# All drive products by GpSimd, four states side by side; convolution folded into the projection

## What was changed

The drive products all go to GpSimd. One product is now one channel group times four states, with the four states' values adjacent for each token (`pwb` and `pbrow` are [128, 448, 4]), 1792 elements where a product had 896, and there are three product buffers and two row buffers. VectorE's multiply-and-sum reads and writes one state of it, a step of 16 bytes between elements, in place. The B rows are turned by TensorE (`bT`), copied, and written to memory in that order by four transfers. The projection and the convolution become one accumulation of eight matmuls per channel group, with weights `w_in` times the tap, made once at the start; the mask is applied to `pu` by GpSimd (`real`), and the `xi` copies of ScalarE fall away. The front uses four banks in place of three, the decays four as before, and the places are reset.

```diff
-NWB, NBROW = 8, 3
+NWB, NBROW = 3, 2
+NQ = 4
+NQUAD = NS // NQ
...
+BEFORE_ACT = [("xhat0", -18), ("xhat1", -17), ("xhat2", -16), ("xhat3", -15), ("u", -12), ("xc0", 4), ("xc1", 4),
+              ("xc2", 4), ("xc3", 4), ("dt0", 11), ("exp0", 11), ("dt1", 12), ("exp1", 12), ("ln0", 13), ("dt2", 13),
+              ("exp2", 14), ("ln1", 14), ("dt3", 14), ("exp3", 15), ("ln2", 15), ("ln3", 16)]
+BEFORE_POOL = [("real", -11)]
+BEFORE_PE = [("xT", -13), ("conv0", -11), ("conv1", -8), ("conv2", -5), ("conv3", -1), ("xp", 5), ("bT", 9), ("dt0", 9),
+             ("dt1", 9), ("dt2", 9), ("dt3", 9), ("sum0", 15), ("sum1", 16), ("sum2", 17), ("sum3", 18)]
+BEFORE_DVE = [("xp", 8), ("bT", 10), ("relu0", 11), ("relu1", 12), ("lg0", 12), ("relu2", 13), ("lg1", 13), ("relu3", 14),
+              ("lg2", 15), ("lg3", 16), ("later0", 17), ("w0", 17), ("later1", 18), ("w1", 18), ("later2", 19),
+              ("w2", 19), ("later3", 20), ("w3", 20), ("near", -9)]
...
+        preal = psb("preal", [P, PRE + HALO])
+        pconv = psb("pconv", [P, KD, NTAP, DI])
...
-        pwb = [psb(f"pwb{k}", [P, 2, BLK]) for k in range(NWB)]
-        pbrow = [psb(f"pbrow{k}", [P, BLK]) for k in range(NBROW)]
+        pwb = [psb(f"pwb{k}", [P, BLK, NQ]) for k in range(NWB)]
+        pbrow = [psb(f"pbrow{k}", [P, BLK, NQ]) for k in range(NBROW)]
...
-        front_bank = [bank[0], bank[1], bank[2]]
-        pdecay = [y_ps[0], y_ps[1], unit[0], unit[2]]
-        pwide = unit[1]
+        front_bank = [unit[2], bank[0], bank[1], bank[2]]
+        pdecay = [y_ps[0], y_ps[1], unit[0], unit[1]]
...
             def rows_out(k):
-                sp.wait_ge(*marked("xp_sb", k))
+                sp.wait_ge(*marked("bT_sb", k))
                 if k >= 2:
                     sp.wait_ge(*steps_used((k - 1) * NSTEP))
-                sp.dma_start(pbrow_d[k % 2, :, :], pxp[k % 2][0:NS, :]).then_inc(b_wr, 16)
+                for j in range(NTURN):
+                    sp.dma_start(pbrow_d[k % 2, :, j * PB:(j + 1) * PB, :].rearrange("c p q -> p c q"), pbt[:, j, :, :])\
+                        .then_inc(b_wr, 16)
+
+            def rows_back(k, c):
+                r = k * NQUAD + c
+                sp.wait_ge(b_wr, 16 * NTURN * (k + 1))
+                if r >= NBROW:
+                    sp.wait_ge(*products((r - NBROW + 1) * 2 * DG - 1))
+                sp.dma_start(pbrow[r % NBROW][:, :, :], pbrow_d[k % 2, c, :, :][None, :, :].to_broadcast([P, BLK, NQ]))\
+                    .then_inc(b_rows_in[r % NBROW], 16)
...
+        def pool_front(pool, name, k):
+
+            r0 = batch_and_place(k)[1]
+            pool.wait_ge(*marked("u", k))
...
+            nc.gpsimd.tensor_tensor(pu[:, :, :], pu[:, :, :], preal[:, None, r0:r0 + BLKX].to_broadcast([P, KD, BLKX]),
+                                    ALU.mult).then_inc(b_pool, 1)
...
-            if not on_dve(s):
-                wait_wb(pool, s)
-                dst, w, row = wb_operands(s)
-                nc.gpsimd.tensor_tensor(dst, w, row, ALU.mult).then_inc(b_wb_pool, 1)
+            k, c, g, half = of_step(s)
+            if half:
+                return
+            r, unit_ = k * NQUAD + c, s // 2
+            if c == 0:
+                pool.wait_ge(*marked(f"w{g}", k))
+            pool.wait_ge(b_rows_in[r % NBROW], 16 * (r // NBROW + 1))
+            if unit_ >= NWB:
+                pool.wait_ge(*steps_used(2 * (unit_ - NWB + 1)))
+            nc.gpsimd.tensor_tensor(pwb[unit_ % NWB][:, :, :], pdrive[k % 2][:, g, :, None].to_broadcast([P, BLK, NQ]),
+                                    pbrow[r % NBROW][:, :, :], ALU.mult).then_inc(b_wb_pool, 1)
...
-            elif name[:2] == "xi":
-                g = int(name[2])
-                act.wait_ge(*marked(name, k))
-                if k:
-                    act.wait_ge(*marked(f"conv{g}", k - 1))
-                a_.activation(pxi[:, g, :], pbank[name, k][:, 0:BLKX], ACT.Copy).then_inc(b_act, 1)
...
-            elif name[:2] == "xi":
-                pe.wait_ge(*marked("row", 0))
-                pe.wait_ge(*marked("u", k))
-                dst = pbank[name, k][:, 0:BLKX]
-                for j in range(KD):
-                    t.matmul(dst, w_in[:, j, g * P:(g + 1) * P], pu[:, j, :], start=(j == 0), stop=False)
-                last = t.matmul(dst, pbias[:, g * P:(g + 1) * P], preal[0:1, r0:r0 + BLKX], start=False, stop=True)
             elif name[:4] == "conv":
-                pe.wait_ge(*marked(f"xi_sb{g}", k))
+                pe.wait_ge(*marked("real", k))
                 if k == 0:
                     pe.wait_ge(small_done, SMALL)
-                for tap in range(NTAP):
-                    last = t.matmul(pbank[name, k][:, 0:BLK], pconv[:, g, tap, :],
-                                    pxi[:, g, NTAP - 1 - tap:NTAP - 1 - tap + BLK], start=(tap == 0), stop=(tap == NTAP - 1))
+                for j in range(KD):
+                    for tap in range(NTAP):
+                        last = t.matmul(pbank[name, k][:, 0:BLK], pconv[:, j, tap, g * P:(g + 1) * P],
+                                        pu[:, j, NTAP - 1 - tap:NTAP - 1 - tap + BLK],
+                                        start=(j == 0 and tap == 0), stop=(j == KD - 1 and tap == NTAP - 1))
...
+            elif name == "bT":
+                pe.wait_ge(*marked("xp_sb", k))
+                for j in range(NTURN):
+                    last = t.transpose(pbank[name, k][0:PB, BLK + j * NS:BLK + (j + 1) * NS],
+                                       pxp[k % 2][0:NS, j * PB:(j + 1) * PB], ident[0:NS, 0:NS])
...
-            if on_dve(s):
-                wait_wb(dve, s)
-                v.tensor_tensor(*wb_operands(s), ALU.mult).then_inc(b_wb_dve, 1)
...
             for j in range(2):
-                g = 2 * h + j
+                part = pwb[s // 2 % NWB][:, :, 2 * half + j]
                 dve.wait_ge(b_decay, 2 * s + j + 1)
-                v.scalar_tensor_tensor(pwb[s % NWB][:, j, :], pdecay[(2 * s + j) % NDEC][:, 0:BLK], 1.0,
-                                       pwb[s % NWB][:, j, :], ALU.mult, ALU.mult,
-                                       accum_out=pstate[:, b, q, g, n:n + 1]).then_inc(b_used, 1)
+                v.scalar_tensor_tensor(part, pdecay[(2 * s + j) % NDEC][:, 0:BLK], 1.0, part, ALU.mult, ALU.mult,
+                                       accum_out=pstate[:, b, q, g, c * NQ + 2 * half + j:c * NQ + 2 * half + j + 1])\
+                    .then_inc(b_used, 1)
...
-                for g in range(DG):
-                    for tap in range(NTAP):
-                        v.tensor_scalar(pconv[:, g, tap, :], ident[:, :], cw[:, g, tap:tap + 1], None, ALU.mult)\
-                            .then_inc(small_done, 1)
+                dve.wait_ge(front_in, 16 * len(load_front))
+                for tap in range(NTAP):
+                    v.tensor_tensor(pconv[:, :, tap, :], w_in[:, :, 0:DI], cw_row[:, None, :, tap].to_broadcast([P, KD, DI]),
+                                    ALU.mult).then_inc(small_done, 1)
```

More of the change, by code:

```diff
@@ L66 @@
 NSTEP = NS * NPAIR
-NWB, NBROW = 8, 3
-ROW_EVERY, ROW_FIRST = 4, 1
+NWB, NBROW = 3, 2
+NQ = 4
+NQUAD = NS // NQ
+NTURN = 4
+PB = BLK // NTURN
 NBANK = 3
@@ L172 @@
[L172 to L181, removed]
@@ L188 @@
+REPLACES = {"xT0": "dt0", "xT1": "dt1", "conv0": "dt2", "conv1": "dt3", "conv2": "xT0", "conv3": "xT1",
+            "xp": "conv0", "dt0": "conv1", "dt1": "conv2", "dt2": "conv3", "dt3": "bT"}
 EARLY_FROM = 1
@@ L312, in program @@
         pu = psb("pu", [P, KD, BLKX])
-        pxi = psb("pxi", [P, DG, BLKX])
         pxc = psb("pxc", [P, DG, BLK])
+        psoft = psb("psoft", [P, 2, DG, BLK])
+        plog, pcor = psoft[:, 0, :, :], psoft[:, 1, :, :]
+        cw_row = psoft[:, :, :, :].rearrange("p a g t -> p (a g t)")[:, 0:DI * NTAP].rearrange("p (d t) -> p d t", t=NTAP)
+        preal = psb("preal", [P, PRE + HALO])
+        pconv = psb("pconv", [P, KD, NTAP, DI])
+        pbt = psb("pbt", [PB, NTURN, NQUAD, NQ])
+        pones = psb("pones", [P, 1])
+        pdrive, plater = [psb("pdrive0", [P, DG, BLK])], [psb("plater0", [P, DG, BLK + 1])]
         pxp_all = psb("pxp", [48, 2, BLK])
         pxp = [pxp_all[:, k, :] for k in range(2)]
[L317 to L323, removed]
         psb = lambda name, shape, dt=F32: sb(name, shape, dt, steps_mem)
@@ L340, in program @@
         la_raw = w_d[0:LR, :, :].rearrange("p k d -> p (k d)").rearrange("p (i d) -> p i d", i=NLIN)
-        pbrow_d = nc.dram_tensor("before_rows", [2, NS, BLK], F32, kind="Internal").ap()
-        front_bank = [bank[0], bank[1], bank[2]]
-        pdecay = [y_ps[0], y_ps[1], unit[0], unit[2]]
-        pwide = unit[1]
+        pbrow_d = nc.dram_tensor("before_rows", [2, NQUAD, BLK, NQ], F32, kind="Internal").ap()
+        front_bank = [unit[2], bank[0], bank[1], bank[2]]
+        pdecay = [y_ps[0], y_ps[1], unit[0], unit[1]]
         NDEC = len(pdecay)
         b_in = [sem(f"before_loaded{k}") for k in range(2)]
```

(146 more changed lines are left out.)

18 lines of the change are left out of this document (2 added, 16 removed).

## The program it belongs to

```python
xz = x @ in_proj_w                       # x: layer norm of the input, 256 wide; xi, z: 512 wide
xi, z = jnp.split(xz, 2, axis=-1)
xc = _silu(depthwise_conv4(xi) + conv_b)
dt, Bm, Cm = jnp.split(xc @ x_proj_w, [16, 32], axis=-1)
dt = softplus(dt @ dt_proj_w + dt_proj_b)
A = -jnp.exp(A_log)                      # 512 x 16
def step(h, inp):
    dA = jnp.exp(dt_t[..., None] * A)
    h = dA * h + dt_t[..., None] * B_t[:, None, :] * x_t[..., None]
    y = jnp.sum(h * C_t[:, None, :], axis=-1)
```

## The kernel as it stood

| what | us |
|---|---|
| median of 3 runs | 1017.72 (1017.57 to 1047.72) |
| the profiled execution | 1019.88 |
| its span, slowest core | 1018.1 (all: 1005.4 to 1018.1) |
| busy in the stretch 134 to 731 us (the 8 blocks' steps), 597 us | PE 405.9, DVE 459.4, ACT 417.0, GpSimd 393.7 |
| busy in 260 to 330 us, inside it | PE 53.9, DVE 51.4, ACT 47.5, GpSimd 45.5 of 70.0 |
| granted TensorE clock in 134 to 731 us | 0.77 of full speed |

### One profiled run, no edit

How to read it: one execution, slowest core, us unless ns; L and a number is a source line. 1 busy time by engine, 2 the same in 40 slices (tenths; PEclk the granted TensorE clock), 3 DMA queues, 4 the chain that set the end, 5 groups by cost and what they waited for, 6 DMA issues and landing times. The chain is left out here.

```text
span 1018.1 us, 8986 instructions; the slowest of 8 cores (1005.4 to 1018.1 us)
## 1 busy us (share of the span) xinstructions
PE 700.1 (69%) x1956; PEld 361.4 (35%) x1956; DVE 723.3 (71%) x1759; ACT 597.1 (59%) x1123; POOL 587.0 (58%) x399
## 2 busy tenths in 40 slices
PE   0998776877777876876876876153075687587884
PEld 0344332323322322322322322031053465465653
DVE  1989049749859959769769769976689998794121
ACT  1142167567677677577577576768474856464333
POOL 1383537648657658657667567595775775562121
PEclk9988597697797797787887887565588789798888
DMA  6881201211101112111111111111111111110000
GB/s 151 203 224 41 72 9 46 55 28 38 61 30 43 50 37 46 55 27 47 55 27 47 37 35 43 42 29 47 50 34 50 51 47 46 48 42 0 1 1 21
DMA packets 44007, 51.29 MB, mean 50 GB/s; under 512 B 10542, under 2 KB 38514, under 8 KB 43954
## 3 DMA queue, kind: packets, MB, share of 16 engines
q1 hardware_dynamic: 40210, 50.55, 18.1%
q10 hardware_dynamic: 3744, 0.18, 0.3%
HBM read 49.90 MB, written 0.82 MB: 50 GB/s over the span
## 5 line engine op out<-in xcount | busy, mean ns | idle before, releaser
L656 POOL TENSOR_TENSOR pwb<-pdrive,pbrow 128x896 f32<-128x896 f32 x192 | 396.1, 2091 | 210.9 <-DVE pwb L858 192.8
L858 DVE SCALAR_TENSOR_TENSOR pwb<-y_ps,pwb 128x448 f32<-128x448 f32 x256 | 149.1, 619 | 90.4 <-ACT y_ps L727 80.1
L858 DVE SCALAR_TENSOR_TENSOR pwb<-unit,pwb 128x448 f32<-128x448 f32 x256 | 149.2, 620 | 65.9 <-ACT unit L727 54.7
L727 ACT ACTIVATE y_ps<-plater,aneg 128x448 f32<-128x448 f32 x256 | 151.5, 623 | 38.2 <-DVE pwb L858 37.5
L727 ACT ACTIVATE unit<-plater,aneg 128x448 f32<-128x448 f32 x256 | 151.7, 624 | 31.3 <-DVE pwb L858 31.3
L763 PE MATMUL bank<-pxi,pconv 128*128 128x448 f32 x256 | 113.6, 590 | 11.4 <-ACT pxc L692 6.3
L1418 POOL TENSOR_TENSOR drive<-wx,rows 128x1024 f32<-128x1024 f32 x32 | 75.7, 2366 | 36.6 <-DVE unit L1591 31.8
L756 PE MATMUL bank<-pu,w_in 128*128 128x452 f32 x128 | 75.2, 723 | 21.3 <-ACT pu L678 21.3
L780 PE MATMUL bank<-pdrive,ident 128*128 128x448 f32 x62 | 43.2, 788 | 63.1 <-DVE pcor L827 63.1
L1591 DVE TENSOR_TENSOR_SCAN unit<-unit,drive 128x512 f32<-128x512 f32 x64 | 76.3, 1220 | 12.7 <-ACT unit L1171 9.8
L685 ACT ACTIVATE pxi<-bank 128x452 f32<-128x452 f32 x32 | 17.5, 546 | 104.6 <-PE bank L757 104.6
(11 more groups left out here) (292 smaller groups left out, 1274.9 us busy)
## 6 DMA issues: line engine op xcount, KB each, us to landing
pbrow<-before_rows SPq DMA_DIRECT2D x96, 224.0 KB, 3.2
rows<-rows_scratch SPq DMA_DIRECT2D x32, 256.0 KB, 3.4
px<-in_before_dram SPq DMA_DIRECT2D x15, 448.0 KB
w_f<-in_L_attn_ffn_w_dram SPq DMA_DIRECT2D x2, 1024.0 KB
w_l<-in_L_ffn_qweights_dram SPq DMA_DIRECT2D x1, 1536.0 KB, 10.1
lora_scale<-in_L_ffn_scales_dram SPq DMA_DIRECT2D x2, 768.0 KB, 10.7
w_in<-in_L_attn_in_proj_w_dram SPq DMA_DIRECT2D x2, 512.0 KB, 8.0
w_qkv<-attn_in_proj_weight_dram SPq DMA_DIRECT2D x1, 768.0 KB
```

The costliest lines, as they stand in the source:

```text
L656: nc.gpsimd.tensor_tensor(dst, w, row, ALU.mult).then_inc(b_wb_pool, 1)
L727: nc.scalar.activation(pdecay[q % NDEC][:, 0:BLK], plater[k % 2][:, g, 0:BLK], ACT.Exp, scale=aneg[:, g, n:n + 1]).then_inc(b_decay, 1)
L858: v.scalar_tensor_tensor(pwb[s % NWB][:, j, :], pdecay[(2 * s + j) % NDEC][:, 0:BLK], 1.0, pwb[s % NWB][:, j, :], ALU.mult, ALU.mult, accu ...
```

## Timing with the edit

Change in run time: +2.2%.

The changed kernel takes 1040.88 us in the median (1037.85 to 1044.29, 4 runs) where the kernel before takes 1018.5 us beside it: 1.022 times as long, with a 95% interval of 1.018 to 1.027. So it is slower, and whether by more than 2% stays open. Forecast were 945 us.

The account below looks back on a forecast made before the run. No engine was taken as full: in-order engines block one another in 8 blocks of 74.6 us. Blocks of about 65 us save 76 us, set-up adds 5: 1018 - 76 + 5 = 947 us; predicted 945 us, range 900 to 988 us.

Parts of the forecast that it names:

- The multiply-sums stay near 0.62 us if the step of 16 bytes costs nothing: VectorE's 64 multiply-sums a block keep their 0.62 us each, provided the 16 byte step is free.
- the central sum: Whole kernel: 1018 us, less 76 us over the 8 blocks, plus 5 us of set-up, gives 947 us.
- 8.7 us of products that VectorE gave away: VectorE, per block: 8 products of 1.08 us are removed, 8.7 us.
- The way to the other side: Strided multiply-sum at 1.24 us: VectorE needs 79 us plus 13 us front work a block; kernel near 1160 us; slower 0.07.
- The removal of the block on ScalarE: Blocks: ScalarE's waits at the copies of `xi` for TensorE's projection go, about 10 us a block.
- GpSimd's rate: GpSimd's 16 larger products a block: 1.8 ns an element with one operand repeated, 3.2 us each, 52 us a block.
- TensorE becomes the fullest engine, 60 us a block, with 5 us of waiting: Blocks: TensorE has 60 us of work, 5 us of mutual waiting remain, so a block takes about 65 us.
- 24 + 8 + 32 passes: TensorE, per block: the matmul passes counted before the change, against 64 of about 0.59 us after.
- products of 4.1 us: Milder miss: GpSimd's products at 2.3 ns an element give GpSimd 68 us a block and 970 us; no chance of its own.
- The set-up: Before the blocks: longer by some 5 us through the wider weight product and larger loads.

## Afterwards

### Why the prediction was wrong

**Main cause.** The new layout makes VectorE's multiply-and-sum (which multiplies decay and product of one state and sums over the tokens) step through the product tile 16 bytes at a time, which takes it from 0.62 to 1.00 us, 512 times, and puts it on the path. With that operand made adjacent and nothing else touched, the changed kernel took 959.3 us in place of 1040.9, and so was 6% faster than before instead of 2% slower.

**"The multiply-sums stay near 0.62 us if the step of 16 bytes costs nothing": this step failed.** The condition was stated, no row of the kernel before had such an access, and the central sum took it as met. Back to back the operation is issued every 0.89 us in place of 0.55. Times 64 that is 22 us more in each of the 8 blocks, against 8.7 us of products that VectorE gave away. Its busy share between 200 and 600 us rose from 75% to 97%.

The Trainium skill, "SBUF — State Buffer", section "Door 1: The DMA port swizzle", says that full rate needs at least two accesses to each 16-byte line. The runs agree: with every second float (8 bytes, two to a line) the operation took 0.62 us, with every fourth (one to a line) 0.97 to 1.00 us. The same note counts a step of four floats as free, and there the measurement decides against it.

**The way to the other side was named and only over-sized.** I gave the strided operation twice its time, 1.24 us, and 1160 us for the kernel. It was 1.6 times, 1.00 us, and 1041 us. What was wrong was the weight: slower got 7%, though no row stood for this price.

**The removal of the block on ScalarE was right in kind, but it was not enough alone.** ScalarE's copies of the projected input had to wait for TensorE's projection and held up the decays behind them in program order, 54 us in 400. These waits are gone. With adjacent values for VectorE the blocks take 62 to 69 us after the first, mostly 66, where 65 were forecast and 75 were measured before. But this needs GpSimd's cheap product too: with adjacent values and a product of 4.00 us the middle blocks took 74 to 76 us and the kernel 1023.3 us, no better than before. With the strided access VectorE filled what was freed: the blocks from the second to the sixth took 74 to 77 us, as before. The first, seventh and last became 12, 9 and 3 us longer. Less the 4 us by which the steps begin earlier, that is the loss, 22 us between the two medians. Against the run with adjacent values every block is 8 to 12 us longer.

**GpSimd's rate was nearly right.** Forecast were 3.2 us a product from a multiply that repeats one operand side by side; measured were 3.4 us. Laid out state by state, with the same 1792 elements, it took 4.0 us and the kernel 1023.3 us instead of 959.3. So it is mostly the repeated operand that makes it cheap (2.23 to 1.90 ns an element), and the larger instruction does little (2.33 to 2.23).

**"TensorE becomes the fullest engine, 60 us a block, with 5 us of waiting" missed as well.** TensorE was busy 290 us of 400 in the changed kernel (about 54 us of 75 a block) and 297 of 400 with adjacent values (49 of 66): fewer than in the kernel before (305 of 400, 57 us a block). Nothing in the count asked for more. The sum put 24 + 8 + 32 passes before; the trace has 16 + 8 + 32 and 8 for the spread rows, as many as the 64 after. With adjacent values GpSimd was the fullest, 342 of 400 us, some 57 us a block, and the waiting around it was over 9 us. So 65 us came out nearly right by luck: the engine was another, and the waiting nearly twice as long. Where GpSimd had more to do the luck ended. For products of 4.1 us the prediction had 68 us a block and 970 us; with products of 4.0 us and adjacent values it was 74 to 76 us and 1023.3 us.

**The rest of the gap, 947 forecast against 959 with adjacent values,** lies for the most part in the first block. The sum took 9.5 us off each of the 8 blocks, 76 us. With adjacent values they lost 57 us together, and the first none of it (79.1 against 79.6 us). In its timeline VectorE stands 20.8 us for one decay, because ScalarE waits in program order for the folded convolution of the next block's front, whose 64 passes run from 127 to 154 us, across the start of the steps at 130.7; for later blocks they are placed eleven of 32 steps ahead. The last block stayed 4 us over the 65. This is read from the trace; no run moved that front. The set-up, which was to cost 5 us more, made up for a part: the steps began 4 us earlier than before, at 130.7 in place of 134.6 us.

### What to carry to other kernels

A layout that makes one engine's access cheap must be priced on every engine that touches the tile: here it was worth 64 us on GpSimd and cost 82 us on VectorE, and only the difference shows in the kernel's time (1040.9 us with the layout, 1023.3 us without it on either engine). When a sum rests on "if this access costs nothing" and no row shows such an access, give the other outcome a chance that fits ignorance and not 7%. Two values of float side by side (8 bytes) would have left VectorE at its full rate; whether GpSimd's product stays cheap with two was not tried.

### What the runs showed of the hardware

**A strided side costs once.** A VectorE multiply-and-sum of 448 floats a partition, with one operand in PSUM, takes 0.62 us at steps of 4 and 8 bytes in SBUF. At 16 bytes it takes 0.97 us (median) when it reads so or writes so, and 0.98 us when it does both. GpSimd has little part in this: in the changed kernel the median is 0.96 us with no product running and 0.99 us with one.

**Two kinds of VectorE operation wait for GpSimd's running instruction to end, and sometimes for the next too.** The correction (e + 1) - 1, a step of each block's front on 448 values a partition, reads and writes SBUF only. It takes 0.38 us when no product runs and much longer when one does. The changed kernel's timeline (start, length, engine, line):

```profile
399.96 3.51 POOL L629 TENSOR_TENSOR pwb<-pdrive,pbrow 128x1792 f32<-128x1792 f32 x1 [0.86 <-DVE pwb L810]
400.33 3.38 DVE L785 TENSOR_SCALAR psoft<-plater 128x448 f32<-128x448 f32 x1
403.64 0.94 DVE L810 SCALAR_TENSOR_TENSOR pwb<-y_ps,pwb 128x448 f32<-128x448 f32 x1
...
405.99 0.38 DVE L785 TENSOR_SCALAR psoft<-plater 128x448 f32<-128x448 f32 x1
```

The first ends at 403.71, just behind the product that ended at 403.47; the second met none. With GpSimd's products back to back, in the run whose multiply-and-sum took adjacent values, it took 6.88 us, two products long (GpSimd's row holds three in a row):

```profile
226.49 10.07 POOL L629 TENSOR_TENSOR pwb<-pdrive,pbrow 128x1792 f32<-128x1792 f32 x3
...
229.93 6.88 DVE L785 TENSOR_SCALAR psoft<-plater 128x448 f32<-128x448 f32 x1
236.73 0.61 DVE L812 SCALAR_TENSOR_TENSOR pwb<-y_ps,pwb 128x448 f32<-128x448 f32 x1
```

Of the 28 corrections in the blocks of that run 16 took over 1 us, and each of these ended 0.25 us after a product of GpSimd had ended. So longer GpSimd instructions make such corrections longer: at most 1.5 us before with products of 2.1 us, up to 3.5 us in the changed kernel, 6.9 us where the products follow each other without a gap. The 28 took 63 us of VectorE there, of which 28 times 0.38, 11 us, are work. Written with two inputs from SBUF it waited as long (up to 7.1 us, the kernel at 964.9 us). What the kernel would take without this wait was not measured. The multiply-and-sum, with one input in PSUM, does not wait: in the run with adjacent values its mean is 0.618 us with a product running all through it (401 times) and 0.614 us with none (67 times).

The Trainium skill, "SBUF — State Buffer", section "Who interferes with whom", says this of both forms: a two-port mode of a one-input operation takes the port pair that VectorE shares with GpSimd for a whole instruction and blocks, and two SBUF inputs contend with GpSimd's reads, while an operation with at most one SBUF input outside those modes does not contend. The traces agree: up to 6.88 us for the one-input form, up to 7.12 us for the two SBUF inputs, 0.62 us for the multiply-and-sum. That the one-input correction runs in a two-port mode is inferred from its 0.38 us alone, against 0.62 us for the two-input form; no view shows the mode.
